# Attention over a sorted edge list: scan batches of four groups instead of eight, and a shorter look-ahead

**Trace summary.** The page is one execution under the profiler, slowest core; times in us unless marked ns, Lnnn a source line. Parts: engine busy times, 40 slices in busy tenths (PEclk is TensorE's granted clock), DMA queues, the critical chain, the costliest instruction groups (busy, mean ns, idle before and its releaser), DMA issues. The chain is left out here.

```text
span 14287.4 us, 325430 instructions
## 1 busy us (share of the span) xinstructions
PE 9253.7 (65%) x66133; PEld 8189.2 (57%) x66134; DVE 7200.6 (50%) x24813; ACT 6192.2 (43%) x17506; POOL 9642.6 (67%) x10336
## 2 busy tenths in 40 slices
PE   5888888555556455666455556455556555556999
PEld 4888888445555444555445555445555455554599
DVE  5555555444445344445344444344445344445888
ACT  2444444334444334444344444344444222224887
POOL 2777665577776577776677775777774777773166
PEclk6555555555566555566555667555566778888999
DMA  7322222233333233323233232333322444445754
GB/s 89 54 51 49 47 45 41 45 54 54 54 54 55 46 54 54 54 54 51 50 54 54 54 53 47 63 54 54 54 53 35 106 109 113 114 116 167 237 147 137
DMA packets 1978506, 1026.52 MB, mean 72 GB/s; under 512 B 1607645, under 2 KB 1661116, under 8 KB 1977535
## 3 DMA queue, kind: packets, MB, share of 16 engines
q0 software_dynamic: 300288, 630.00, 20.4%
q1 hardware_dynamic: 1589416, 256.23, 12.2%
q10 hardware_dynamic: 87848, 131.57, 2.6%
HBM read 875.68 MB, written 142.21 MB: 71 GB/s over the span
## 5 line engine op out<-in xcount | busy, mean ns | idle before, releaser
L1015 POOL DMA_INDIRECT rows<-node_table,idx x9384 | 9078.7, 967 | 3809.6 <-issue 2896.8
L1438 PE MATMUL bank<-rows,hx 128*128 x14080 | 3244.2, 402 | 1183.9 <-DVE acc L1249 1153.6
L1438 PEld LDWEIGHTS bank<-rows,hx 128*128 128x128 f32 x14080 | 2803.8, 296 | 1444.4 <-issue 1388.6
L1125 DVE SCALAR_TENSOR_TENSOR work<-lane_row,group_base,dst_of 128x512 bf16<-128x512 f32 x2200 | 1656.2, 753 | 3679.9 <-issue 3056.3
L1511 ACT ACTIVATE hx<-hx 128x1 f32<-128x1 f32 x1760 | 356.1, 202 | 4348.5 <-DVE hx L1229 4288.3
L1505 ACT ACTIVATE hx<-work,hx 128x128 f32<-128x128 bf16 x7040 | 2223.3, 386 | 27.7 <-ACT hx L1519 23.6
L1355 PE MATMUL bank<-half_ident,work 128*128 128x128 bf16 x8800 | 1232.7, 289 | 1095.9 <-DVE work L1125 715.6
L1355 PEld LDWEIGHTS bank<-half_ident,work 128*128 128x128 bf16 x8800 | 737.5, 124 | 1312.5 <-DVE work L1125 758.4
L1495 ACT ACTIVATE hx<-bank 128x512 bf16<-128x512 bf16 x1760 | 1017.3, 578 | 236.4 <-PE bank L1355 215.1
L2042 PE MATMUL bank<-ident,work 128*128 128x128 f32 x1760 | 581.7, 331 | 822.9 <-DVE spare L2069 455.9
L2230 POOL TENSOR_SCALAR spare<-lane_row,edge_dst 128x128 f32<-128x128 f32 x880 | 537.6, 621 | 677.7 <-DVE edge_dst L2311 424.3
(11 more groups left out here) (393 smaller groups left out, 15035.3 us busy)
## 6 DMA issues: line engine op xcount, KB each, us to landing
rows<-edge_features SPq DMA_DIRECT2D x831, 256.0 KB, 2.8
rows<-node_table,idx POOLq DMA_INDIRECT x9384
edge_features<-work ACTq DMA_DIRECT2D x440, 256.0 KB
work<-in_edge_attr SPq DMA_DIRECT2D x48, 256.0 KB, 7.5
node_table<-acc ACTq DMA_DIRECT2D x147, 65.0 KB
idx<-sources_by_quad SPq DMA_DIRECT2D x150, 32.0 KB
node_table<-hx SPq DMA_DIRECT2D x7, 458.5 KB, 4.4
node_table<-hx SPq DMA_DIRECT2D x1, 3209.5 KB
```

The lines of the kernel that those rows point to most:

```text
L1015: nc.gpsimd.indirect_dma_start(rows[:, s, q * TW:(q + 1) * TW], None, tables[layer % 2], bass.IndirectOffsetOnAxis(ap=idx[:, half, s, q:q ...
L1125: nc.vector.scalar_tensor_tensor(out=mask[:, k, :].rearrange("p (q c) -> p q c", c=P), in0=lanes_by_tile, scalar=base_of(i), in1=quad_dst( ...
L1438: ins = nc.tensor.matmul(bank[4 + r][:, 0:P + 1], room.weighted[:, r, q * P:(q + 1) * P], rows[:, at(slot), q * TW:q * TW + P + 1].rearran ...
```

**Starting point.**

| what | before |
|---|---|
| device time, median of 3 runs | 14,297.93 us |
| the profiled execution's own time | 14,289.19 us |
| its span | 14,287.4 us |
| TensorE busy (matmul) | 9,253.7 us, 65% |
| VectorE busy | 7,200.6 us, 50% |
| ScalarE busy | 6,192.2 us, 43% |
| GpSimd busy | 9,642.6 us, 67% |
| gathers on GpSimd (L1015) | 9,384, 9,078.7 us busy, 967 ns each |
| mask on VectorE (L1125) | 2,200, 1,656.2 us busy, 753 ns each; 3,679.9 us idle before it |
| mean granted TensorE clock | 0.646 |

**Task.**

```python
def _gat_layer(x, src, dst, ea, W, We, a_src, a_dst, a_edge, b, n):
    h = x @ W
    e = ea @ We
    s = (h @ a_src)[src] + (h @ a_dst)[dst] + e @ a_edge
    s = jax.nn.leaky_relu(s, NEG_SLOPE_ATT)
    smax = jax.ops.segment_max(s, dst, num_segments=n)
    ex = jnp.exp(s - jax.lax.stop_gradient(smax)[dst])
    denom = jax.ops.segment_sum(ex, dst, num_segments=n)
    alpha = ex / denom[dst]
    out = jax.ops.segment_sum(h[src] * alpha[:, None], dst, num_segments=n)
    return out + b
...
x0 = _gat_layer(x, src, dst, ea, Ws[0], ...)          # self loops are added to src, dst, ea
h = x0
for i in range(MID):                                  # MID = 3
    c = _gat_layer(h, src, dst, ea, Ws[i + 1], ...)
    h = (1.0 - ALPHA) * c + ALPHA * x0
    h = (1.0 - beta) * h + beta * (h @ mid_ws[i])
    h = jax.nn.leaky_relu(h, 0.01)
return _gat_layer(h, src, dst, ea, Ws[L - 1], ...)
...
e = (x_dst - x_src) @ theta_w.T + x_src @ phi_w.T     # the edge network behind it
```

**Modification.** A scan batch holds four groups (16 tiles) instead of eight (32 tiles). Records are read seven groups ahead instead of eleven, and the offsets that follow from the batch shrink with it. SyncE opens slots six quads ahead of the quad that it relays instead of three. On VectorE the table words of the next step are loaded behind the mask of this step (except in the last of 16 steps of the loop's body), and one word of them is checked against its range at run time instead of all three.

```diff
+BATCH_GROUPS = 4
...
-                stage(i, (k + offset) % unroll, turn * (unroll // UN) + (k + offset) // UN)
+                stage(i, (k + offset) % unroll, turn * (unroll // BATCH_GROUPS) + (k + offset) // BATCH_GROUPS)
...
-    NBATCH = NG // UN
-    TILES = UN * G
-    LOOK, VALUES, TURNED, ADDED = 11, 9, 10, 2
+    NBATCH = NG // BATCH_GROUPS
+    TILES = BATCH_GROUPS * G
+    LOOK, VALUES, TURNED, ADDED = BATCH_GROUPS + 3, BATCH_GROUPS + 1, BATCH_GROUPS + 2, 2
...
-        def group_words(eng, r, low, high, waited_against=False):
+        def group_words(eng, r, low, high, waited_against=None):
...
-                min_val=0, max_val=NQ - 1, skip_runtime_bounds_check_because=None if waited_against else IN_RANGE)
-            return [nc.s_assert_within(w, min_val=0, max_val=n - 1, skip_runtime_bounds_check_because=IN_RANGE)
-                    for w, n in zip(words, (NB, NQ, RING, NB, NB, RING)[low:high])]
+                skip_runtime_bounds_check_because=IN_RANGE)
+            return [nc.s_assert_within(w, min_val=0, max_val=n - 1,
+                                       skip_runtime_bounds_check_because=None if i == waited_against else IN_RANGE)
+                    for i, (w, n) in enumerate(zip(words, (NB, NQ, RING, NB, NB, RING)[low:high]))]
...
-                software_pipeline(sp, NQ, TURN, [(12, load_idx), (0, relay), (3, open_slot)])
+                software_pipeline(sp, NQ, TURN, [(12, load_idx), (0, relay), (6, open_slot)])
...
-                return (k // UN) % 2, (k % UN) * G
+                return (k // BATCH_GROUPS) % 2, (k % BATCH_GROUPS) * G
...
+                def step_words(s):
+
+                    return group_words(dve, s + LOOK, 1, 4, waited_against=0)
...
-                    now["quad"], now["slot"], now["late_block"] = group_words(dve, s + LOOK, 1, 4, waited_against=True)
+                    now["quad"], now["slot"], now["late_block"] = now.pop("next", None) or step_words(s)
...
                                                    op0=ALU.add, op1=ALU.is_equal).then_inc(edges_made, 1)
+                    if (k - LOOK) % AHEAD != AHEAD - 1:
+                        now["next"] = step_words(i - LOOK + 1)
...
-                    if k % UN:
+                    if k % BATCH_GROUPS:
```

More of the change, by code:

```diff
@@ L173, in gnn_kernel @@
     HW = L + 1
-    assert PREP % UN == 0 and NG + LOOK + ADDED < ROWS <= NR and AHEAD == 2 * UN and AHEAD >= LOOK + ADDED + 3
-    assert NG + 8 <= NR and NB < 64 and QT <= P and LAST % G == 0 and UN == BATCH and TILES == 32
+    assert PREP % UN == 0 and NG + LOOK + ADDED < ROWS <= NR and AHEAD % (2 * BATCH_GROUPS) == 0 and AHEAD >= LOOK + ADDED + 3
+    assert NG + 8 <= NR and NB < 64 and QT <= P and LAST % G == 0 and UN == BATCH and TILES <= 32
     assert ET % (2 * CH) == 0 and P % ED == 0 and CQ * G * ED == GE and NQ % CQ
@@ L1184, in shift_edges @@
                     n = 2 if first else 1
-                    dve.wait_ge(values_spread, g0 + i + UN)
+                    dve.wait_ge(values_spread, g0 + i + BATCH_GROUPS)
                     dve.wait_ge(tops_turned, b0 + b + 1)
@@ L1363, in spread_values @@
                     pe.wait_ge(mask_copied, g0 + i + 1)
-                    if k % UN == 0 and again(i, AHEAD):
+                    if k % BATCH_GROUPS == 0 and again(i, AHEAD):
                         pe.wait_ge(scan_chain, (b0 + b - 1) * SCAN_LINKS)
@@ L1377, in turn_edges @@
                     edge = room.edge[:, r, :, :]
-                    pe.wait_ge(edges_made, 2 * (g0 + i + UN))
-                    if again(i, UN):
+                    pe.wait_ge(edges_made, 2 * (g0 + i + BATCH_GROUPS))
+                    if again(i, BATCH_GROUPS):
                         pe.wait_ge(scan_chain, (b0 + b) * SCAN_LINKS)
@@ L1405, in sum_change @@
                     r, t = place_of(k)
-                    if k % UN == 0:
+                    if k % BATCH_GROUPS == 0:
                         pe.wait_ge(scan_chain, (b0 + b + 1) * SCAN_LINKS)
@@ L1814, in _ @@
                 quads_before, quads_long_before = counts_f[:, 7, :], counts_f[:, 8, :]
-                for lag in (0, 1, 12, 2, 6, 13):
+                for lag in (0, 1, LOOK + 1, 2, 6, LOOK + ADDED):
                     c.link(nc.vector.tensor_scalar_add(numbers, group_no[:, :], -float(lag)))
@@ L1821, in _ @@
                                                        op0=ALU.mult))
-                    if lag in (0, 1, 12):
+                    if lag in (0, 1, LOOK + 1):
                         c.link(nc.vector.tensor_mul(crossed, crossed, by_group(step)))
                         c.link(nc.vector.reduce_sum(shared, crossed, AX.X))
-                        to = {0: quads, 1: quads_before, 12: quads_long_before}[lag]
+                        to = {0: quads, 1: quads_before, LOOK + 1: quads_long_before}[lag]
                         c.link(nc.vector.tensor_sub(to, numbers, shared))
@@ L1830, in _ @@
                         c.link(nc.vector.tensor_scalar_min(blocks_done, blocks_done, float(NB - 1)))
-                        c.link(nc.vector.tensor_copy(rows_i[:, :, {2: 4, 6: 0, 13: 3}[lag]], blocks_done))
+                        c.link(nc.vector.tensor_copy(rows_i[:, :, {2: 4, 6: 0, LOOK + ADDED: 3}[lag]], blocks_done))
                 c.link(nc.vector.tensor_tensor(out=fresh_f, in0=quads, in1=quads_before, op=ALU.not_equal))
@@ L1984, in fetch @@
                 def fetch(j):
-                    now["quad"], now["slot"], _, now["block"] = group_words(act, j + 2, 1, 5, waited_against=True)
+                    now["quad"], now["slot"], _, now["block"] = group_words(act, j + 2, 1, 5, waited_against=0)
                 def place_rows(i, k, turn):
```

**Predicted.** GpSimd's gathers were taken to bound layers 1 to 4, the consumers layer 0. 75 us from the drains at five boundaries and 80 in layer 0 made 155 us saved, hence 14,140 us, range 13,970 to 14,330.

**Effect.** Run time went up by 0.98%.

The kernel after takes 14,436.93 us (median of six runs, 14,431.18 to 14,440.09) against 14,294.70 us before (14,289.45 to 14,300.69): a ratio of 1.0098, 95% interval 1.0085 to 1.0111, so it is 1% slower, about 142 us. The forecast was 14,140 us, with a range of 13,970 to 14,330.

The account below looks back on a forecast made before the run.

Parts of the forecast that it names:

- Layers 1 to 4 keep their gather pace: In layers 1 to 4 GpSimd's gathers, 1.28 us each, set the pace; VectorE's step, near 4.05 us against 4.5, stays faster.
- The hidden load and the saved checks, 1.05 us a group, pay for the second scan, 1.05 us.: On VectorE, per group: loading behind the 0.75 us mask hides about that, fewer checks save perhaps 0.3; batches of four cost 1.05 more.
- Seven groups of look-ahead instead of eleven win about 15 us at each end of a layer.: At five layer boundaries, four of some 17 steps leave each drain: about 15 us net each, 75 us.
- Layer 0 wins perhaps 80 us.: In layer 0, where consumers set the pace, steadier batches and earlier slots win perhaps 80 of a 250 us gap.
- The strongest way to the other side: Layers 1 to 4: load hides less than second scan costs, VectorE's step becomes 4.8 us, about 14,700 us; slower had 0.22.

**Why the prediction was wrong.**

The main cause of the slowdown is the batches of four, with the shorter look-ahead that comes with them. They run the segmented scan twice as often, and a scan over 16 tiles takes VectorE 6.85 us where one over 32 takes 7.46, so a group costs 1.71 us of scan instead of 0.93. With the table words still loaded behind the mask (the hidden load, from here on, with the saved range checks), going back to batches of eight (with their look-ahead, and slots three ahead, a depth that alone changes nothing: 14,430.76 us) measured 14,283.80 us instead of 14,436.93. The two profiles, 161 us apart, differ by 102 us in layer 0 (2,221 to 2,323 us), where the consumers set the pace, by 151 us in GpSimd's four waits for a new table behind layers 1 to 4 (391 to 542 us), where VectorE sets it, and by 7 us in the pause behind layer 0. Against these stand 100 us by which the gathers of layers 1 to 4, from first to last, were shorter: hold-ups cost them 256 instead of 374 us. That the second scan and not the shorter look-ahead lengthens the ends is read from VectorE's busy time there (2.5 to 3.2 us a step); no run parts the two.

The forecast added up 75 us won at the layers' ends, 80 in layer 0 and nothing lost in the gathers of layers 1 to 4. The profiles before and after show 79 us lost in the pauses behind the layers (71 of them in the four waits for a table), 8 won in layer 0, and 94 lost in the gathers from first to last. Another 21 us were won behind the last gather, which the sum did not have.

Point by point:

- *"Layers 1 to 4 keep their gather pace", since VectorE's step stays near 4.05 us against the 4.5 that the gathers allow.* VectorE's part was right: a full cycle of four steps took 4.14 us each, and GpSimd's idle times inside these layers, beyond the usual pause between two gathers, stayed at 36 us (38 before). The step that failed is the next one, from "the consumers keep up" to "the pace stays": the gather itself grew longer. A gather that starts 0.1 to 0.6 us behind the start of VectorE's mask operation ends only 0.82 us behind the mask's end, and the gathers of layers 1 to 4 lost 256 us beyond 945 ns each instead of 159, of which 231 instead of 149 in this way. The 97 us more stand against 142 us in all.
- *The hidden load and the saved checks, 1.05 us a group, pay for the second scan, 1.05 us.* Both terms were too large for the middle of a layer, where they nearly balance: a step without a scan fell by 0.57 us (2.80 to 2.23), and a batch's scan now adds 1.91 us a group to it (4.14 less 2.23) instead of the 1.25 estimated before, 0.66 more. The step that failed is taking this balance for every stretch. In the last 40 steps of layer 1 a step takes 4.64 us before, 4.21 with the hidden load alone (0.43 won), and 5.36 with batches of four on top (1.15 lost). And what the load did win went elsewhere: with it alone the kernel measured 14,283.80 us, no gain. Layer 0 fell by 110 us and the waits between layers by 80, but the gathers of layers 1 to 4 lost 374 us instead of 159. With the numbers of the lanes, which the mask compares with, read from PSUM, a change that nearly ends the hold-ups, the same kernel measured 13,935.34 us.
- *Seven groups of look-ahead instead of eleven win about 15 us at each end of a layer.* From the last logits to the last sum the time fell by 16 us (52.3 to 36.5), as forecast. But the sum left out that VectorE also finishes the blocks of nodes in the last 49 groups, and has no room there: the last 40 steps went from 4.64 to 5.36 us, the consumers stood 32 us further behind when the gathers ended (42.2 to 74.5 us), and each wait grew by 15 to 20 us. This term was to give 75 us at five boundaries; at the four measured as waits for a table it took 71.
- *Layer 0 wins perhaps 80 us.* It won 8. The hidden load gave 110, and the batches of four took 102. TensorE is the busiest engine there (85% of the stretch from 1000 to 2000 us before, 88% after) and waits mostly for VectorE, so the two set the pace together.
- *The strongest way to the other side was VectorE's step at 4.8 us all through layers 1 to 4, with 14,700 us.* With the load put back at the head of the step this nearly came: 4.72 us a step, slots waited for, 14,794.07 us. In the change as made, the loss came from the ends of the layers and the gathers instead.

How the hold-up was settled: gathers end 0.82 us behind the mask that met their start; with masks made by four one-tensor compares their loss fell to 39 us (at the price of 1.44 us per mask and 14,866.28 us); with the same mask operation at the same 745 ns, one tensor in PSUM, it fell to 17 us and the time by 221 us to 14,215.82. So it is the mask's second tensor in SBUF and not VectorE's busy time. The Trainium skill's page "SBUF — State Buffer", section "Who interferes with whom", says that a VectorE instruction with two SBUF inputs contends with a GpSimd instruction that reads SBUF. The trace agrees if the gather counts as such an instruction: its list of indices lies in SBUF, but no run here shows which access of the gather waits.

Behind the last gather all kernels with the new table-word code are some 21 us shorter (1,223 to 1,224 us against 1,243.9). The new code also checks one word instead of all on ScalarE in the edge network, an edit that the forecast did not consider. The hidden load alone with batches of eight and the batches of four without the hidden load both show the 21 us, and the saved checks are what they share; no run has them alone.

Left open is why the mask meets the gathers more often in one schedule than in another; with the load back at the head and batches of four they still lost 252 us.

**What to carry to other kernels.**

Halving a batch of small chained operations may halve almost nothing of each one (here a scan of half the tiles took 6.85 us against 7.46), so price it as twice the operations, and price it in the stretch where that engine has the least room, which here was the end of each layer and not its middle. When another engine is freed, ask what its operations will meet: with the table words' load moved behind the mask and nothing else, the 190 us won in layer 0 and between the layers were lost again in GpSimd's gathers. An operand moved from SBUF to an idle PSUM bank left the mask at 745 ns and gave 221 to 348 us (14,436.93 to 14,215.82, and 14,283.80 to 13,935.34).

**What the runs showed of the hardware that was not expected.**

- A VectorE operation with two tensors in SBUF (128x512, 0.75 us) holds up an indirect gather of GpSimd that starts 0.1 to 0.6 us behind its start: the gather then ends 0.82 us after the operation, up to 0.5 us late. A mask that starts behind the gather's start leaves it at 945 ns (median). With one of the tensors in PSUM the operation takes the same 745 ns and the gathers take 945 ns.
- A compare of 128x128 with two per-partition scalars took 359 ns, so four of them take nearly twice as long as one operation of 128x512 (747 ns).
- A scan operation of 128 columns takes as long over 16 partitions as over 32 (469 ns both).
